# Graph network on one core: the search collects its places as rows of one bank, with a sliding weight matrix

## The edit

For each group `place` took, for each of 4 tiles, three products with a 2-column right operand, so that the places stood in columns (edge on the partition), and VectorE copied 8 columns per group. Now the products are turned round: a matrix of 98 columns, all zero but one or two, is the stationary operand, and the 512 edges of the group are the moving columns. The place of group g lands on rows g and 49 + g of one PSUM bank, where all groups add up. After the last group VectorE copies the 98 rows, TensorE transposes them in four pieces, and VectorE computes the indices from the result. The `every` argument of the GpSimd helpers has the value 2 at every call, as before; it is left out here.

```diff
-        place_w = sb("place_w", [P, 4], FP16)
+        place_w = sb("place_w", [P, 2, 3 * GROUPS - 1], FP16)
-        places = shared[:, 0, 0:2 * ETILES].rearrange("p (n c) -> p n c", c=2)
+        place_rows = src_bc[0:2 * GROUPS, 0, :]
...
-            def keep_places(g):
-                if is_group(g):
-                    dve.wait_ge(pos_done, g + 1)
-                    v.tensor_copy(places[:, g * TILES:(g + 1) * TILES, :],
-                                  psE[2 + g % 2][:, 0:2 * TILES]
-                                  .rearrange("p (n c) -> p n c", c=2)).then_inc(places_done, 1)
...
             def lead_a():
-                dve.wait_ge(places_done, GROUPS)
+                dve.wait_ge(pos_done, GROUPS)
+                v.tensor_copy(place_rows[:, :], psE[2][0:2 * GROUPS, :]).then_inc(places_kept, 1)
                 dve.wait_ge(s_own, 1)
                 v.tensor_copy(own_row, idx[:, 3, 0:ETILES]).then_inc(s_place, 1)
                 dve.wait_ge(s_place, 1)
-                v.scalar_tensor_tensor(out=to_match, in0=places[:, :, 0], scalar=-float(P), in1=own_row, op0=ALU.add,
-                                       op1=ALU.subtract).then_inc(s_place, 1)
+                dve.wait_ge(places_turned, 1)
+                turned = psE[3][:, 0:TILES * 2 * GROUPS].rearrange("p (t c g) -> p t c g", t=TILES, c=2)
+                by_tile = [a.rearrange("p (g t) -> p t g", t=TILES) for a in (own_row, to_match)]
+                v.scalar_tensor_tensor(out=by_tile[1], in0=turned[:, :, 0, :], scalar=-float(P), in1=by_tile[0],
+                                       op0=ALU.add, op1=ALU.subtract).then_inc(s_place, 1)
                 dve.wait_ge(s_place, 2)
-                v.tensor_tensor(to_match, to_match, places[:, :, 1], ALU.mult).then_inc(s_place, 1)
+                v.tensor_tensor(by_tile[1], by_tile[1], turned[:, :, 1, :], ALU.mult).then_inc(s_place, 1)
...
-            v.memset(place_w[:, 1:2], 1.0)
-            v.memset(place_w[:, 2:3], float(P))
-            v.memset(place_w[:, 3:4], 0.0)
+            v.memset(place_w[:, :, :], 0.0).then_inc(place_cleared, 1)
+            dve.wait_ge(place_cleared, 1)
+            v.memset(place_w[:, 0, 2 * GROUPS - 1:2 * GROUPS], 1.0)
+            v.memset(place_w[:, 1, GROUPS - 1:GROUPS], float(P))
...
-            v.tensor_copy(place_w[:, 0:1], row_number[:, :])
+            v.tensor_copy(place_w[:, 0, GROUPS - 1:GROUPS], row_number[:, :])
...
                     pe.wait_ge(match_done, g + 1)
-                    wait(pe, places_done, g - 1)
-                    for t in range(TILES):
-                        to = psE[2 + q][:, 2 * t:2 * t + 2]
-                        t_.matmul(to, match[:, q, cut(t)], place_w[:, 0:2], start=True, stop=False,
-                                  skip_group_check=True)
-                        t_.matmul(to, steps[:, r, 0, cut(t)], place_w[:, 2:4], start=False, stop=False,
-                                  skip_group_check=True)
-                        last = t_.matmul(to, steps[:, r, 1, cut(t)], place_w[:, 2:4], start=False, stop=True,
-                                         skip_group_check=True)
-                    last.then_inc(pos_done, 1)
+                    to = psE[2][0:2 * GROUPS, :]
+                    here = slice(GROUPS - 1 - g, 3 * GROUPS - 1 - g)
+                    t_.matmul(to, place_w[:, 0, here], match[:, q, :], start=g == 0, stop=False, skip_group_check=True)
+                    t_.matmul(to, place_w[:, 1, here], steps[:, r, 0, :], start=False, stop=False, skip_group_check=True)
+                    t_.matmul(to, place_w[:, 1, here], steps[:, r, 1, :], start=False, stop=g == GROUPS - 1,
+                              skip_group_check=True).then_inc(pos_done, 1)
...
             def lead_a():
                 pe.wait_ge(match_done, GROUPS)
-                pe.wait_ge(places_done, GROUPS)
+                pe.wait_ge(places_kept, 1)
+                w = 2 * GROUPS
+                for t in range(TILES):
+                    last = t_.transpose(psE[3][:, t * w:(t + 1) * w], place_rows[:, cut(t)], ident[0:w, 0:w])
+                last.then_inc(places_turned, 1)
...
+                    if g == 0:
+                        pe.wait_ge(s_place, 3)
                     transpose4(psE[3], zT[:, g % 2, :], bt_done)
```

More of the change, by code:

```diff
@@ L174, in gnn_program @@
         pos_done = sem("pos_done")
-        places_done = sem("places_done")
+        place_cleared = sem("place_weights_cleared")
+        places_kept = sem("places_kept")
+        places_turned = sem("places_turned")
         x_loaded = sems("x_loaded", SLOTS)
@@ L479, in _, with pace, pause, gather @@
             SRC, DST, SCAT, PLACE = range(4)
-            issued = [0]
+            issued, done_at = [0], [0]
             limit = pool.alloc_register("last_row")
             pool.reg_mov(limit, N - 1)
-            def pace(kw):
+            def pace(kw, every):
                 issued[0] += 1
-                if issued[0] % 2 == 0:
+                if issued[0] % every == 0:
                     kw["engine_sem"] = s_issued
-            def issued_pair():
-                if issued[0] % 2 == 0:
-                    pool.wait_ge(s_issued, issued[0] // 2)
+            def pause(every):
+                if issued[0] % every == 0:
+                    done_at[0] += 1
+                    pool.wait_ge(s_issued, done_at[0])
                     pool.nop().then_inc(s_paused, 1)
-            def gather(to, table, what, t, done):
+            def gather(to, table, what, t, done, every):
                 kw = {}
-                pace(kw)
+                pace(kw, every)
                 nc.gpsimd.indirect_dma_start(to, None, table, bass.IndirectOffsetOnAxis(idx[:, what, t:t + 1], 0),
                                              **kw).then_inc(done, 16)
-                issued_pair()
+                pause(every)
             def scatter(table, frm, t, done):
                 kw = {}
-                pace(kw)
+                pace(kw, 2)
                 nc.gpsimd.indirect_dma_start(table, bass.IndirectOffsetOnAxis(idx[:, SCAT, t:t + 1], 0), frm, None,
                                              bounds_check=limit, oob_is_err=False, **kw).then_inc(done, 16)
-                issued_pair()
+                pause(2)
             def gather_src(g):
@@ L513, in gather_src @@
                 for t in range(TILES):
-                    gather(edge_rows[:, cut(g * TILES + t)], x, SRC, g * TILES + t, src_gathered[r])
+                    gather(edge_rows[:, cut(g * TILES + t)], x, SRC, g * TILES + t, src_gathered[r], 2)
             def gather_dst(g):
@@ L520, in gather_dst @@
                 for t in range(TILES):
-                    gather(xd_rows[:, r, cut(t)], x, DST, g * TILES + t, dst_gathered[r])
+                    gather(xd_rows[:, r, cut(t)], x, DST, g * TILES + t, dst_gathered[r], 2)
             for g in range(SRC_FIRST):
@@ L544, in _ @@
                 for t in range(TILES):
-                    gather(edge_rows[:, cut(g * TILES + t)], x1e_table, PLACE, g * TILES + t, z_gathered[r])
+                    gather(edge_rows[:, cut(g * TILES + t)], x1e_table, PLACE, g * TILES + t, z_gathered[r], 2)
             def stores_needed(g):
@@ L680, in step_s @@
                 recip(n)
-                keep_places(s - 3)
             def lead_a():
-                dve.wait_ge(places_done, GROUPS)
+                dve.wait_ge(pos_done, GROUPS)
+                v.tensor_copy(place_rows[:, :], psE[2][0:2 * GROUPS, :]).then_inc(places_kept, 1)
                 dve.wait_ge(s_own, 1)
```

## The program it belongs to

```python
edge_index = jnp.stack([src, dst])
x = _layernorm(x + _L0_gnn_ref(x, edge_index, ...), axis=-1)   # relu([x_d, x_s - x_d] @ W1 + b1) @ W2 + b2, segment_max over dst
x = _layernorm(x + _L1_gnn_ref(x, edge_index, ...), axis=-1)   # res + mlp(x + segment_sum(x[src], dst))
```

## The kernel as it stood

| what | value |
|---|---|
| time, median of three runs | 1269.36 us (1268.9 to 1269.82) |
| profiled execution: its own time, its span | 1267.66 us, 1265.9 us |
| busy: TensorE (PE), VectorE (DVE), ScalarE (ACT), GpSimd (POOL) | 84%, 77%, 69%, 60% |
| last product of `place` in the search | 273.75 us |
| first transposes of gathered rows, stage A | 276.94 us |
| gathers of source rows on GpSimd, first and last start | 9.8, 487.0 us |
| gathers of destination rows, first and last start | 162.0, 609.7 us |
| gathers by place, first and last start | 649.5, 949.4 us |
| waits in stage A for destination rows, by TensorE's weight loads | 20.9 us, 11 times |

### Profiler output for the unedited kernel

How to read it: one execution, slowest core, us unless ns; L and a number is a source line. 1 busy time by engine, 2 the same in 40 slices (tenths; PEclk the granted TensorE clock), 3 DMA queues, 4 the chain that set the end, 5 groups by cost and what they waited for, 6 DMA issues and landing times.

```text
span 1265.9 us, 27115 instructions
## 1 busy us (share of the span) xinstructions
PE 1066.8 (84%) x7267; PEld 815.8 (64%) x7267; DVE 979.3 (77%) x4126; ACT 879.0 (69%) x3581; POOL 764.8 (60%) x798
## 2 busy tenths in 40 slices
PE   4699999998788888888879999999999999995000
PEld 3477777775555555555548888888888888884000
DVE  6588888879889889999968777777777999993000
ACT  2688787887667667777757888888888777774000
POOL 5666666666666666666136666666666666656666
PEclk9899999999999999999989999999999999998555
DMA  4577877756667767777556666666664666662111
GB/s 131 171 230 227 234 225 233 226 181 188 190 192 207 193 195 207 211 203 210 171 181 192 190 204 193 190 188 189 194 194 155 201 202 209 204 203 105 39 39 38
DMA packets 172195, 232.05 MB, mean 183 GB/s; under 512 B 25508, under 2 KB 90641, under 8 KB 172044
## 3 DMA queue, kind: packets, MB, share of 16 engines
q1 hardware_dynamic: 145372, 180.84, 46.0%
q0 software_dynamic: 25088, 48.94, 15.2%
q10 hardware_dynamic: 1584, 0.53, 0.2%
HBM read 129.48 MB, written 102.96 MB: 184 GB/s over the span
## 4 chain that ended last, share of the span: by engine, by line
PE 37%; issue 22%; DMA 19%; POOL 17%; ACT 3%; DVE 1%; POOLq 1%; SPq 0%; ACTq 0%; DVEq 0%
DMA edge_rows<-in_x,idx 7%; POOL edge_rows L499 7%; PE psY L1104 6%; PE psY L1103 6%; PE psH L1112 6%; DMA xd_rows<-in_x,idx 5%; DMA out<-edge_rows,idx 5%; POOL xd_rows L499 5%; POOL out L506 5%; PE psE L1104 3%; PE psE L1103 3%; PE psE L1250 3%; PE psE L1096 3%; PE psT L1096 3%; ACT junk L940 1%
## 5 line engine op out<-in xcount | busy, mean ns | idle before, releaser
L1103 PE MATMUL psY<-wc,hT 128*128 128x128 f32 x1568 | 306.7, 278 | 2.2 <-ACT o_rows L965 1.9
L1104 PE MATMUL psY<-wcr,xT 128*128 128x128 f32 x1568 | 305.7, 277 | 0.0
L499 POOL DMA_INDIRECT edge_rows<-x1e_table,idx x196 | 192.3, 981 | 147.4 <-DMA edge_rows<-x1e_table,idx 76.0
L506 POOL DMA_INDIRECT out<-edge_rows,idx x196 | 193.3, 986 | 120.7 <-DMA out<-edge_rows,idx 68.9
L499 POOL DMA_INDIRECT edge_rows<-in_x,idx x196 | 188.9, 964 | 115.6 <-DMA edge_rows<-in_x,idx 70.8
L499 POOL DMA_INDIRECT xd_rows<-in_x,idx x196 | 187.7, 958 | 115.2 <-DMA xd_rows<-in_x,idx 70.7
L1103 PEld LDWEIGHTS psY<-wc,hT 128*128 128x128 f32 x1568 | 243.6, 194 | 16.7 <-issue 16.7
L1104 PEld LDWEIGHTS psY<-wcr,xT 128*128 128x128 f32 x1568 | 241.0, 194 | 0.0
L940 ACT ACTIVATE junk<-psY 128x128 f32<-128x128 f32 x784 | 208.5, 300 | 42.9 <-PE psY L1104 41.9
L1112 PE MATMUL psH<-xT,wc 128*128 128x512 f32 x392 | 205.6, 606 | 17.2 <-DVE deltas L671 9.6
L592 DVE TENSOR_SCALAR x<-x_in,mv,rs 128x128 f32<-128x128 f32 x784 | 218.6, 351 | 0.5
(11 more groups left out here) (122 smaller groups left out, 1933.2 us busy)
## 6 DMA issues: line engine op xcount, KB each, us to landing
x_in<-in_x SPq DMA_DIRECT2D x196, 256.0 KB
out<-o_rows SPq DMA_DIRECT2D x196, 256.0 KB
src_bc<-src_dram SPq DMA_DIRECT2D x49, 256.0 KB, 4.4
mask<-mask_dram SPq DMA_DIRECT2D x98, 128.0 KB, 3.8
x1e_table<-edge_rows SPq DMA_DIRECT2D x49, 256.0 KB, 3.8
x1e_table<-shared SPq DMA_DIRECT2D x49, 256.0 KB, 2.8
x1eT_spill<-x1eT SPq DMA_DIRECT2D x49, 256.0 KB, 3.0
x1eT<-x1eT_spill SPq DMA_DIRECT2D x49, 256.0 KB
```

The source lines that it names most:

```text
L499: nc.gpsimd.indirect_dma_start(to, None, table, bass.IndirectOffsetOnAxis(idx[:, what, t:t + 1], 0), **kw).then_inc(done, 16)
L506: nc.gpsimd.indirect_dma_start(table, bass.IndirectOffsetOnAxis(idx[:, SCAT, t:t + 1], 0), frm, None, bounds_check=limit, oob_is_err=False ...
L1103: t_.matmul(to[:, cut(t)], h[:, cut(t)], wc2[:, :], start=t == 0, stop=False, skip_group_check=True)
L1104: last = t_.matmul(to[:, cut(t)], xt[:, cut(t)], wcr[:, :], start=False, stop=t == TILES - 1, skip_group_check=True)
```

## Forecast, written ahead of the run

The prediction took TensorE to bound the search, making the next stage start some 18 us late (16.7 products, 1.5 lead-in); 11 taken back leaves 7, passed on whole: 1269.4 + 7 is 1276 us, range 1270.5 to 1285.

## Measured

New time over old: 1.0045, so close to no change.

| | kernel before | changed kernel |
|---|---|---|
| time, median | 1269.57 us | 1274.66 us |
| ratio of the times | | 1.0045, 95% interval 1.0034 to 1.0056 |
| span of the profiled execution | 1265.9 us | 1271.4 us |
| first transposes of destination rows (stage A begins) | 277.37 us | 294.54 us |
| first gather by place | 649.51 us | 654.04 us |

What follows compares the result with a forecast made beforehand.

Steps and rivals of the forecast that it cites:

- The cost of the products: Search stage, TensorE: three 512-column products cost 0.64 us against 0.30 for twelve short; 0.34 us a group, 16.7 over 49.
- The lead-in: Between search and next stage: copying 98 rows out of PSUM and four transposes in series add about 1.5 us.
- What stage A takes back: Stage after the search: a later start takes back 10 to 12 us of VectorE's idling; 18 minus 11 leaves 7.
- the delay of the gathers: GpSimd, fifth group of destination rows: first transposes, moved by 18 us, end at 296.2, delaying gathers only about 5.4 us.
- Passing it on to the end: Behind stage A: gathers by place and scatters fill GpSimd to the end, so the stage's delay of 7 us passes whole.
- The way to the other side: Stage A: waits for gathered rows (20.9 us) hide the late start wholly, time about 1269.5 us; chance within 0.2%: 0.14.

Runs made afterwards that it cites:

- the gathers reordered: Changed kernel, with GpSimd gathering the first late group of source rows before the fifth group of destination rows instead of behind it; 1271.82 us, ratio 1.0024.
- the kernel with only two products per group: Changed kernel without the third of its three products (second half of the steps left out of the places); 1271.21 us, ratio 1.0018 to the kernel before.

## Looking back

### Why the prediction was right in direction and size, and which terms were off

I had forecast 1276 us, with 1270.5 to 1285 as range, and 79% for slower. The kernel took 1274.66 us against 1269.57, 5.1 us slower (ratio 1.0045, interval 1.0034 to 1.0056).

**The main cause** is TensorE's time in the search, the stage where TensorE is busy 40.00 of 40 us. Three products with 512 moving columns (edges that stream past the stationary operand) hold it 0.65 us per group where twelve products with 2 moving columns held it 0.30. A step grew from 4.25 to 4.59 us, and stage A began 17.2 us late (294.54 against 277.37). It is shown by doing that alone: with two idle products of 504 and 312 columns per group added to the kernel before, and nothing else of the change, stage A began 16.0 us late and the kernel took 1272.73 us against 1268.97 for the kernel before in the same session (ratio 1.0033, 1.0020 to 1.0047). With a fourth product in the changed kernel, stage A began 27.0 us late and the kernel was 14.8 us slower than before.

**The cost of the products: right.** From the distance of other products of 512 columns I had 0.34 us more per group, 16.7 us for 49 groups; the steps show 0.34 (4.59 less 4.25).

**The lead-in: too large, and small.** I had 1.5 us for the copy of 98 rows and the four transposes. The whole late start is 17.2 us, so about 0.5 us are left for it. The copy, 292.76 to 293.40, runs while TensorE still has the dense unit's products to do, and only the transposes hold it, 0.34 us.

**What stage A takes back: the term that was too small.** Two chains run through stage A, gathers on GpSimd and compute paced by VectorE, and the later one sets the end. For compute I had subtracted 11 us of VectorE's idling, read from two stretches of the stage, from 18 us of late start, and got 7. Over the whole of it there was more to take back. In the kernel before, 32 groups needed 240.7 us; without waits for gathered rows and at the full clock they need 226.1 (with the gathers reordered they took 226.8, with one wait 0.7 us too long). The difference is 14.6 us: 8.8 us of real waiting, and about 5.8 us (an estimate, what is left) that go with 13.6 us at a granted clock of 0.5, whose price the prediction did not look at. Each of the three stretches at 0.5 began within 1.2 us of the end of a wait of 2 us or more for gathered rows, but two more such waits, 2.36 and 2.21 us, brought none; that waiting lowered the clock is so only argued. In the changed kernel the clock stayed at 1.00 through stage A. Compute alone would so have ended 2.6 us late.

I had also named the delay of the gathers, 5.4 us (by the prediction's own times, 296.2 less 291.0, it is 5.2), and left it out of the sum; set beside the 7 it would have changed nothing. But it is the gathers that bound: in the changed kernel the last source gather starts at 491.7 us, 4.7 us late, and the stage ends 4.5 us late. They were 4.9 us late at the fifth group of destination rows, and behind group 23 TensorE waits for them again, 1.94 us at 500.74 where 0.90 is usual. Such waits add 1.9 us to the 2.6, which gives the 4.5. When GpSimd was given source gathers to do while it would have waited for TensorE's first transposes, the changed kernel was only 0.24% slower than before (1.0024, 1.0013 to 1.0036) in place of 0.45%; in the kernel before the same reordering changed nothing (0.9997). That the sum came to 7, close to the 5.1, is partly luck: too small a take-back, with the chain that really ended the stage left out.

**Why the gathers were 4.9 us late: a term that was missing.** I had the delay all from the wait for the first transposes. That wait cost 3.0 (3.84, less the 0.81 to 0.87 that a gather there waits anyway). The rest had grown during the search, where many gathers last a little longer when their issue on GpSimd overlaps certain operations of VectorE. With steps of 4.59 us these meet more often: over the first 176 gathers the excess above 0.944 us sums to 4.8 us, against 3.1 before. In the changed kernel, between 62 and 268 us, each of the 46 gathers longer than 0.955 us overlapped the search's comparisons by 0.80 us on average, each of the 88 others by 0.02. The comparisons are not alone in it. The dense unit's scaling of rows (`x<-x_in,mv,rs`) is a tensor_scalar too, and the longer gathers overlap it more as well: in the kernel before by 0.61 us against 0.23 (the comparisons: 0.34 against 0.15), in the kernel before with the two idle products by 1.12 against 0.22. No gather over 0.955 us was without one of the two.

This term explains why the kernel with only two products per group was still 2.2 us slower than before (ratio 1.0018, 1.0007 to 1.0030), though its gathers never waited for TensorE at that point; I had expected no difference. That VectorE's work sets the lengths of the gathers was shown by exchanging one operation in the kernel with two products: with the comparisons as tensor_tensor the sum rose from 4.6 to 9.7 us, and the ratio to the kernel before from 1.0018 to 1.0040. Why steps of 4.59 us meet worse than those of 4.25 us, and than the about 4.8 us of the kernel with four products (3.1 and 2.6 us in sum), is only argued, from how the steps and the pairs of gathers fall together.

**Passing it on to the end: right.** I had let the stage's delay pass on whole, with GpSimd full behind it. Stage A's delay of 4.5 us is the first gather by place's (649.51 to 654.04), and GpSimd then works to the end; the last scatter starts at 1268.9 us against 1263.4. The last microsecond was added behind stage A; why is open.

**The way to the other side**, that the waits hide the late start wholly, did not come about: of the 17.2 us of late start 12.7 were taken back, 6.9 of them from the waits (20.9 to 7.4 us as the views add them up, 8.8 to 1.9 without the 1.10 us that are idle anyway).

### What to carry to other kernels

Count a product by its moving columns, not by the number of instructions: on a full TensorE twelve products of 2 columns were cheaper than three of 512. When a stage starts late, work out every chain that runs through it, each with its own delay and its own slack, and take the later one; count a chain's slack over the whole stage, and look at the granted clock in it too. Where a gather engine waits for the first use of a buffer, give it other gathers to do in that time.

### What the runs showed of the hardware

A short fp16 product costs little even with a new weights load of 128 columns each time: in one step of the kernel before the twelve start 0.02 to 0.03 us apart.

An indirect gather's issue on GpSimd lasted 0.94 us beside most work of VectorE and 1.0 to 1.5 us beside some of it. Beside tensor_scalar operations (the comparisons, with one fp32 input and fp16 output, and the scaling of rows, fp32 to fp32, all in SBUF) they lasted up to 1.21 us in the search; beside tensor_tensor comparisons with two inputs in SBUF up to 1.37. The Trainium skill (SBUF — State Buffer, section Who interferes with whom) says that VectorE and GpSimd share a port pair, that tensor_scalar can take it in its two-port mode, and that a tensor_tensor with both inputs in SBUF contends with GpSimd's reads. The longer gathers beside both operations, 1.1 and 1.35 us in place of 0.94, agree with that; that the ports are the reason is not shown by a run. The same section infers that descriptor writing is not hindered by a tensor_tensor; the 1.35 us gather and the sum of 9.7 us speak against that, and the measurement decides. When I expected the sum to fall with tensor_tensor, I had followed that part alone: both inputs of these comparisons are in SBUF.

TensorE's granted clock fell to 0.5 for 6.8, 3.4 and 3.4 us in stage A of the kernel before, where TensorE stood idle for up to 4.65 us at a time for gathered rows, and stayed at 1.00 there in the changed kernel, whose longest such wait was 2.18 us.
